# Down projections of a mixture of experts in three passes of rounded operands, split on GpSimd

### What does this kernel compute?

```python
gate, up = jnp.split(gate_up, 2, axis=-1)
gate = jnp.minimum(gate, SWIGLU_LIMIT)
up = jnp.clip(up, -SWIGLU_LIMIT, SWIGLU_LIMIT)
act = (up + 1.0) * gate * jax.nn.sigmoid(SWIGLU_ALPHA * gate)
out = jnp.einsum('nei,edi->ned', act, down_proj) + down_proj_bias
y = jnp.einsum('ned,ne->nd', out, combine.astype(out.dtype))
...
x = x + attention(xn) + ffn(xn)
```

### What does the change do?

The weighed activations and the down weights are split in a rounded high part and a low rest, and each down becomes three rounded passes. GpSimd makes the product (`scale`), the rounded copy (`round_off`; in the first tile ScalarE makes it, `round_aw`) and the rest (`split_aw`). The down weights are split once, by ScalarE and GpSimd. The downs trail by 6 chunks. The clip and the normalisation on VectorE change from an instruction with constant operands to one with a second tensor operand. To make room several buffers share memory (attn with xn, attn_t with xn_rev, qk with u_buf, the comparisons with attn), u_buf has 3 slots, and the bias of the downs goes with the scaled weights. Late downs are placed anew.

```diff
-LAG = 9
+LAG = 6
-SU_SLOTS, AW_SLOTS, P_SLOTS = 4, 9, 12
+SU_SLOTS, U_SLOTS, RAW_SLOTS, AW_SLOTS, P_SLOTS = 4, 3, 2, 6, 12
...
             def down(k):
                 if k == 0:
                     pr.fill(Y)
-                    nc.tensor.matmul(Y.ps[:], dn_bias[:], comb_t[:], start=True, stop=False)
+                    nc.tensor.matmul(Y.ps[:], dn_bias[:], comb_scaled, start=True, stop=False)
                 pe.wait_ge(weighted, weighted_n.step())
-                nc.tensor.matmul(Y.ps[:], dn_t[:, k, :], aw_buf[:, k % AW_SLOTS, :], start=False, stop=False).then_inc(slot_free, 1)
+                hi, lo = aw_hi[:, k % AW_SLOTS, :], aw_lo[:, k % AW_SLOTS, :]
+                nc.tensor.matmul(Y.ps[:], dn_lo[:, k, :], hi, start=False, stop=False)
+                nc.tensor.matmul(Y.ps[:], dn_hi[:, k, :], lo, start=False, stop=False)
+                nc.tensor.matmul(Y.ps[:], dn_hi[:, k, :], hi, start=False, stop=False).then_inc(slot_free, 1)
...
             def gate_half(k):
                 n = act_n.step() - SU_SLOTS
-                weighted_n.step()
+                scaled_n.step()
                 if n > 0:
                     act.wait_ge(act_ready, n)
-                    act.wait_ge(weighted, n)
+                    act.wait_ge(scaled, n)
...
             def up_half(k):
                 col = 4 * (k // 2) + k % 2
+                if act_n.now() > U_SLOTS:
+                    act.wait_ge(act_ready, act_n.now() - U_SLOTS)
...
+            def round_aw(k):
+                act.wait_ge(scaled, k + 1)
+                act.wait_ge(slot_free, k + 1)
+                nc.scalar.copy(aw_hi[:, k % AW_SLOTS, :], aw_raw[:, k % RAW_SLOTS, :]).then_inc(aw_rounded, 1)
...
             def normalise():
                 dve.wait_ge(rstd_ready, rstd_n.step())
                 for q in range(TILES):
-                    i = nc.vector.tensor_scalar(xn[:, q, :], x_in[:, q, :], mean_var[:, q, 0:1], rstd[:, q:q + 1],
-                                                ALU.subtract, ALU.mult)
+                    i = nc.vector.scalar_tensor_tensor(xn[:, q, :], x_in[:, q, :], mean_var[:, q, 0:1],
+                                                       rstd[:, q:q + 1].broadcast_to([P, P]), ALU.subtract, ALU.mult)
...
             def clip_up(k):
...
-                u = u_buf[:, k % SU_SLOTS, :]
-                gives("clipped", nc.vector.tensor_scalar(u, u, LIMIT + 1.0, 1.0 - LIMIT, ALU.min, ALU.max))
+                u = u_buf[:, (k + 2) % U_SLOTS, :]
+                gives("clipped", nc.vector.scalar_tensor_tensor(u, u, LIMIT + 1.0, up_low[:].broadcast_to([P, T]), ALU.min, ALU.max))
...
-            def weigh(k):
+            def scale(k):
...
                 pool.wait_ge(act_ready, act_n.step())
-                pool.wait_ge(slot_free, free_n.step() + (2 if k < CHUNKS - AW_SLOTS else 0))
-                nc.gpsimd.tensor_tensor(aw_buf[:, k % AW_SLOTS, :], s_buf[:, k % SU_SLOTS, :], comb_all[:, k // 2, :],
-                                        ALU.mult).then_inc(weighted, 1)
+                if act_n.now() > RAW_SLOTS:
+                    pool.wait_ge(weighted, act_n.now() - RAW_SLOTS)
+                nc.gpsimd.tensor_tensor(aw_raw[:, k % RAW_SLOTS, :], s_buf[:, k % SU_SLOTS, :], comb_all[:, k // 2, :],
+                                        ALU.mult).then_inc(scaled, 1)
+
+            def round_off(k, t):
+                held = max(c for c in range(CHUNKS) if c % AW_SLOTS == k % AW_SLOTS)
+                used = CHUNKS * t + (k if k >= AW_SLOTS else AW_SLOTS - CHUNKS + held)
+                pool.wait_ge(scaled, act_n.now())
+                pool.wait_ge(slot_free, used + 1)
+                nc.gpsimd.tensor_copy(aw_hi[:, k % AW_SLOTS, :], aw_raw[:, k % RAW_SLOTS, :]).then_inc(aw_rounded, 1)
+
+            def split_aw(k):
+                pool.wait_ge(aw_rounded, hi_n.step())
+                nc.gpsimd.tensor_tensor(aw_lo[:, k % AW_SLOTS, :], aw_raw[:, k % RAW_SLOTS, :],
+                                        aw_hi[:, k % AW_SLOTS, :].bitcast(F32), ALU.subtract).then_inc(weighted, 1)
...
             def body(t, last):
                 for k in range(first_chunk(t) - 1, CHUNKS):
-                    weigh(k)
+                    scale(k)
+                    split_aw(k - 1)
+                    if t > 0 or k == 1:
+                        round_off(k, t)
...
                     for k in range(AHEAD - 1):
-                        weigh(k)
+                        scale(k)
+                        if k > 0:
+                            split_aw(k - 1)
+                        round_off(k, t + 1)
```

More of the change, by code:

```diff
@@ L89, in build_layer @@
         gu_lo = sb("gu_lo", [P, 4096], F32R)
-        dn_t = sb("dn_t", [P, CHUNKS, P])
+        dn_hi = sb("dn_hi", [P, CHUNKS, P], F32R)
+        dn_lo = sb("dn_lo", [P, CHUNKS, P], F32R)
         dn_bias = sb("dn_bias", [EXPERTS, P])
@@ L103, in build_layer @@
         minus_half = sb("minus_half", [P, TILES])
+        up_low = sb("up_low", [P, 1])
         x_in = sb("x_in", [P, TILES, P])
@@ L111, in build_layer @@
         xn = sb("xn", [P, TILES, P])
-        attn_t = sb("attn_t", [P, T])
         xn_t = sb("xn_t", [P, T])
@@ L129, in build_layer @@
         recip = sb("recip", [P, TILES, HEADS])
-        attn = sb("attn", [P, TILES, P])
+        attn = xn
         logits = sb("logits", [P, TILES, EXPERTS])
@@ L134, in build_layer @@
         top = sb("top", [P, TILES])
-        diff = sb("diff", [P, TILES * 64])
-        ahead = sb("ahead", [P, TILES * 64])
+        attn_flat = attn[:].rearrange("p q c -> p (q c)")
+        diff, ahead = attn_flat[:, 0:TILES * 64], attn_flat[:, TILES * 64:2 * TILES * 64]
         rank = sb("rank", [P, TILES * EXPERTS])
@@ L145, in build_layer @@
         s_buf = sb("s_buf", [P, SU_SLOTS, T])
-        u_buf = sb("u_buf", [P, SU_SLOTS, T])
-        aw_buf = sb("aw_buf", [P, AW_SLOTS, T])
+        u_buf = sb("u_buf", [P, U_SLOTS, T])
+        qk = u_buf[:, 0:2, :]
+        aw_hi = sb("aw_hi", [P, AW_SLOTS, T], F32R)
+        aw_lo = sb("aw_lo", [P, AW_SLOTS, T], F32R)
+        aw_raw = sb("aw_raw", [P, RAW_SLOTS, T])
+        dn_raw = heads_t[:, :, :].rearrange("p g c -> p (g c)")
+        dn_flat = [w[:].rearrange("p k c -> p (k c)") for w in (dn_hi, dn_lo)]
         gu_raw = probs[:, :, :].rearrange("p s c -> p (s c)")
-        wqk = aw_buf[:, 0, 0:2 * P].rearrange("p (w c) -> p w c", w=2)
-        onehot = aw_buf[0:BUCKETS, 1, 0:SPAN]
-        dist = aw_buf[0:HEADS, 3, 0:SPAN]
+        wqk = s_buf[:, 0, 0:2 * P].rearrange("p (w c) -> p w c", w=2)
+        onehot = s_buf[0:BUCKETS, 1, 0:SPAN]
+        dist = s_buf[0:HEADS, 3, 0:SPAN]
         dist_dram = nc.dram_tensor("dist_dram", [HEADS, SPAN], F32, kind="Internal")
@@ L173, in build_layer @@
         BANKS = [GATE, UP, *S, PV, Y, M0, M1]
-        loaded = {n: sem(n + "_loaded") for n in ("attn_w", "first", "router", "ffn_bias", "v_w", "late_w", "dn", "hot", "x", "x_res",
-                                                  *(f"gu{c}" for c in range(8)), *(f"bias{g}" for g in range(NG)))}
+        loaded = {n: sem(n + "_loaded") for n in ("attn_w", "first", "router", "ffn_bias", "v_w", "late_w", "wo", "hot", "x", "x_res",
+                                                  *(f"gu{c}" for c in range(8)), *(f"dn{c}" for c in range(4)), *(f"bias{g}" for g in range(NG)))}
         bias_whole = sem("bias_whole")
@@ L290, in store_combine @@
                 pr.wait(M1.free, pr.skip(M1))
-                if weighted_n.now() > 0:
-                    pr.wait(weighted, weighted_n.now())
+                if scaled_n.now() > 0:
+                    pr.wait(scaled, scaled_n.now())
                 sp.dma_start(comb_dram.ap(), comb_scaled).then_inc(comb_stored, 16)
@@ L313, in _ @@
             load_bias(2)
+            load("late_w", dn_bias[:], ins["dn_bias"])
+            for c in range(4):
+                load(f"dn{c}", dn_raw[:, 512 * c:512 * c + 512], ins["dn_t"].rearrange("p k c -> p (k c)")[:, 512 * c:512 * c + 512])
+            load_bias(3)
+            spread_combine(1)
             for c in range(6, 8):
                 load_gu(c)
[L316 to L320, removed]
+            load("wo", wo_t[:], ins["wo_t"])
             load("x_res", x_res[:], x_view[0])
@@ L350, in _ @@
             pr.skip(M0, 2)
-            weighted_n.step(AHEAD - 1)
+            scaled_n.step(AHEAD - 1)
             pr.skip(S[0])
@@ L545, in body @@
                     if t == 0 and k == LAG:
-                        pe.wait_ge(loaded["dn"], 16)
-                        pe.wait_ge(loaded["late_w"], 16 * 2)
+                        pe.wait_ge(dn_bias_ready, 1)
+                        pe.wait_ge(dn_split, 4)
                     if k >= LAG:
@@ L576, in body @@
                         weigh_values(grp - 1, 0)
-                    if grp == 0:
-                        down(next(late))
                     if grp == 5:
@@ L592, in body @@
                     project_v()
-                down(next(late))
                 weigh_values(7, 0)
```

(89 more changed lines are left out.)

18 lines of the change are left out of this document (9 added, 9 removed).

### What does the profiler show before the change?

How to read it: one execution, slowest core, us unless ns; L and a number is a source line. 1 busy time by engine, 2 the same in 40 slices (tenths; PEclk the granted TensorE clock), 3 DMA queues, 4 the chain that set the end, 5 groups by cost and what they waited for, 6 DMA issues and landing times.

```text
span 637.2 us, 10123 instructions
## 1 busy us (share of the span) xinstructions
PE 595.5 (93%) x3596; PEld 345.6 (54%) x3596; DVE 494.6 (78%) x1050; ACT 460.9 (72%) x709; POOL 224.9 (35%) x189
## 2 busy tenths in 40 slices
PE   5889999999999999899998999989999999989996
PEld 3545555564565556555565555655556555555553
DVE  4898876887688966888759887688868887578872
ACT  3767677877678677786778857787668877778663
POOL 5764323443143521534214332243324443053400
PEclk9999999999999999999999999999999999999999
DMA  6840015100340005200061000610024000520000
GB/s 196 288 184 1 3 30 206 48 2 2 123 147 13 4 1 201 82 1 4 1 232 50 2 3 10 223 50 2 2 86 164 17 2 2 174 92 1 3 2 16
DMA packets 27378, 42.56 MB, mean 67 GB/s; under 512 B 2504, under 2 KB 17920, under 8 KB 25152
## 3 DMA queue, kind: packets, MB, share of 16 engines
q1 hardware_dynamic: 27040, 41.77, 19.5%
q10 hardware_dynamic: 288, 0.16, 0.1%
HBM read 26.82 MB, written 2.25 MB: 46 GB/s over the span
## 4 chain that ended last, share of the span: by engine, by line
PE 80%; ACT 8%; DVE 6%; issue 3%; DMA 1%; SPq 0%; POOL 0%; ACTq 0%; DVEq 0%; POOLq 0%
PE y L426 19%; PE scores L458 8%; PE values_misc L470 8%; PE up L368 7%; PE gate L368 5%; PE up L370 4%; PE up L369 4%; PE scores L442 4%; PE gate L370 4%; PE gate L369 4%; PE values_misc L442 3%; PE values_misc L482 3%; ACT scores L638 2%; ACT u_buf L675 2%; DVE probs L907 2%
## 5 line engine op out<-in xcount | busy, mean ns | idle before, releaser
L1081 POOL TENSOR_TENSOR aw_buf<-s_buf,comb_all 128x512 f32<-128x512 f32 x128 | 168.4, 1316 | 274.0 <-DVE s_buf L893 166.7
L907 DVE TENSOR_TENSOR probs<-scores,bias 128x384 f32<-128x384 f32 x256 | 133.8, 550 | 41.8 <-PE scores L459 39.0
L426 PE MATMUL y<-aw_buf,dn_t 128*128 128x512 f32 x256 | 140.7, 631 | 0.0
L693 ACT ACTIVATE probs<-probs 128x768 f32<-128x768 f32 x128 | 106.0, 846 | 46.3 <-DVE probs L907 45.0
L669 ACT ACTIVATE s_buf<-gate,gate_bias 128x512 f32<-128x512 f32 x128 | 87.9, 687 | 35.9 <-PE gate L370 33.0
L675 ACT ACTIVATE u_buf<-up,up_bias 128x512 f32<-128x512 f32 x128 | 88.0, 688 | 29.3 <-PE up L370 28.1
L893 DVE SCALAR_TENSOR_TENSOR s_buf<-s_buf,u_buf 128x512 f32<-128x512 f32 x128 | 106.4, 831 | 2.6
L888 DVE TENSOR_SCALAR u_buf<-u_buf 128x512 f32<-128x512 f32 x128 | 72.8, 568 | 15.6 <-ACT u_buf L675 15.6
L368 PE MATMUL gate<-xn_hi,gu_lo 128*128 128x512 f32 x128 | 78.6, 614 | 4.7 <-ACT s_buf L669 3.9
L458 PEld LDWEIGHTS scores<-q_rows,k_rows 32*128 32x128 f32 x256 | 32.7, 182 | 66.4 <-issue 38.0
L458 PE MATMUL scores<-q_rows,k_rows 32*128 32x256 f32 x256 | 64.4, 380 | 3.5 <-DVE probs L907 1.6
(11 more groups left out here) (112 smaller groups left out, 819.3 us busy)
## 6 DMA issues: line engine op xcount, KB each, us to landing
comb_all<-comb_dram SPq DMA_DIRECT2D x16, 1024.0 KB, 6.1
q_rows<-qk_hi SPq DMA_DIRECT2D x16, 256.0 KB, 4.2
k_rows<-qk_hi SPq DMA_DIRECT2D x16, 256.0 KB, 4.3
x_in<-in_x SPq DMA_DIRECT2D x8, 256.0 KB, 3.2
probs<-in_gu_t SPq DMA_DIRECT2D x8, 256.0 KB, 5.5
bias<-dist_dram SPq DMA_DIRECT2D x4, 512.0 KB, 6.3
q_rows<-qk_lo SPq DMA_DIRECT2D x8, 256.0 KB, 4.3
k_rows<-qk_lo SPq DMA_DIRECT2D x8, 256.0 KB, 4.2
```

What stands on the lines that cost most here:

```text
L426: nc.tensor.matmul(Y.ps[:], dn_t[:, k, :], aw_buf[:, k % AW_SLOTS, :], start=False, stop=False).then_inc(slot_free, 1)
L693: nc.scalar.activation(p, p, ACT.Exp).then_inc(probs_ready, 1)
L907: nc.vector.tensor_tensor(probs[:, u % P_SLOTS, :], s.ps[:, 0:384], bias[:, h, :], ALU.add).then_inc(s.free, 1)
L1081: nc.gpsimd.tensor_tensor(aw_buf[:, k % AW_SLOTS, :], s_buf[:, k % SU_SLOTS, :], comb_all[:, k // 2, :], ALU.mult).then_inc(weighted, 1)
```

### How fast was the old version?

| | |
|---|---|
| time, median of 2 runs | 644.01 us (642.88 to 645.13) |
| profiled execution, its own time | 639.28 us |
| its span | 637.2 us |
| TensorE clock granted | 0.996 of full |
| TensorE busy | 595.5 us, 93% |
| VectorE busy | 494.6 us, 78% |
| ScalarE busy | 460.9 us, 72% |
| GpSimd busy | 224.9 us, 35% |
| float32 downs on TensorE (L426) | 140.7 us |
| GpSimd's multiplies (L1081) | x128, 168.4 us |
| VectorE's clip (L888) | x128, 72.8 us, mean 568 ns |
| VectorE's activate (L893) | x128, 106.4 us, mean 831 ns |

### Faster or slower?

Change in run time: +33.3%.

The changed kernel takes 857.68 us (median of 11 executions) where the kernel before took 641.88 us (10 executions): a ratio of 1.333, interval 1.326 to 1.341. It is slower by 216 us. The ratio is taken over the executions within 1.5% of the fastest of their kernel, so it is not quite that of the medians. The time of one execution goes with TensorE's granted clock: 846.77 us at a mean of 0.769 of full, 860.44 us, the profiled one, at 0.737. The kernel before ran at 0.996.

The account below looks back on a forecast made before the run. The prediction took turns of GpSimd and VectorE as the bound: 69 us a tile less 11 leaves 58 for 47, 9 to 11 us for each of eight tiles, about 75 us; it expected 712 us, between 665 and 755.

Parts of the forecast that it names:

- Three rounded passes save TensorE nearly nothing, 0 to 0.1 us a down: TensorE, 128 downs: three rounded passes in place of one float32 product save 0 to 0.1 us each, 13 us at most.
- GpSimd and VectorE take turns, 4.3 us a chunk: Each chunk: clip and activate cannot run beside GpSimd; its multiply, copy and subtraction plus their waits take 4.3 us.
- 9 to 11 us for each tile: Each of eight tiles: 58 us of turns for 47, so 9 to 11 us more, about 75 us in all.
- Three and a half chunks of GpSimd's part slip into the attention stage at no price: End of a tile's chunks: four activation buffers let this much of GpSimd's work move into the attention stage, taking off 11 us.
- The clock of 0.996 taken as given: TensorE, whole kernel: the prediction has no term for its granted clock and charges no time to it.

### Why was the prediction wrong?

**The main cause.** The largest part of the loss is TensorE's clock in the attention stage, which the prediction left out. A middle tile takes 26.5 us more: 10.0 in the gate stage and 16.5 in the attention stage (55.5 for 39.0). Of the 16.5, 3.7 are a gap in which TensorE sits idle; with that gap filled with useless products the stage took 42.4 us in a tile that kept the full clock, so the other 13 us are the clock, which is at 0.50 for some 40 us of the stage. Over the seven such stages that is some 91 of 221 us, beside 60 us for six gate stages and 26 for the gaps. TensorE has so little to spare there (busy 38.05 of 39.02 us before) that two parts of the change each cost clock. With only the three rounded passes put into the kernel before (with other weights), it took 725.39 us beside 638.45, and a fourth, useless pass brought it back to 649.80: what cost the time is that TensorE was given less work. With only the new order (trail of 6, late downs placed anew) it took 673.58 beside 645.43, 5.8 us of it a wait for the down weights at the start. The gate stage's 10 us are the turns of GpSimd and VectorE: without GpSimd's copy and subtraction the changed kernel took 772.39 us instead of 857.68, and its gate stage 38 us instead of 47.

**Three rounded passes save TensorE nearly nothing, 0 to 0.1 us a down.** Mis-sized: back to back they take 0.70 us, the float32 product 0.87. And the sign of the consequence was wrong. The prediction entered what TensorE saves as zero or a gain. In the attention stage, a saving of 0.17 us a down opened a gap of 0.63 us ahead of the third scores product, the clock fell, and the stage went from 39 to 50 to 53 us.

**GpSimd and VectorE take turns, 4.3 us a chunk.** Right in kind, and near in size: 3.94 us in the trace. GpSimd's copy and subtraction are held by the turns too (1.07 us where the copy takes 0.61 alone, 1.72 for 1.26). VectorE's clip with its constant as a second tensor waits as the activate does: it starts 0.85 us before GpSimd's multiply ends and ends 0.55 us after it (270.06 to 271.46, multiply until 270.91). The old clip, with constants only, was not free of GpSimd either: in the kernel before, one that began at 262.33 beside a multiply from 261.89 to 263.17 took 1.13 us where it takes 0.42 alone. The Trainium skill, "SBUF — State Buffer", section "Who interferes with whom", states that a VectorE instruction with two SBUF inputs contends with a GpSimd instruction that reads SBUF; the trace of the changed kernel agrees, for an input that is one column repeated too.

**9 to 11 us for each tile.** Right for the gate stage: 10.0 us. It came by luck from two errors that cancelled: the turns of sixteen chunks come to 63 us where 69 were forecast, and 5.4 us of them slipped out of the stage where the forecast had 11.

**Three and a half chunks of GpSimd's part slip into the attention stage at no price.** This step failed. What slips is done in turns with VectorE's last clips and activates: four of them take 5.4 us (292.87 to 298.26), the first bias sums begin 5.7 us behind the transposition where it was 2.3, and TensorE waits 3.70 us for them. In the kernel before, its waits of this kind add up to 1.6 us over the whole run, after the change to 30.7.

**The clock of 0.996 taken as given.** The prediction has no term for the clock and gives no reason for leaving it out; this step did most to put the time outside the range, at 13 us for each of seven stages. The clock was a result of how the attention stage was filled, and the change emptied it on three sides: shorter downs, three downs fewer, late bias sums. With a gap of 3.5 us put into the kernel before, and nothing else, the clock fell too, but in six of eight tiles it was back within 5.5 us, behind two float32 downs, and the stage took some 44.8 us; in the first and the last tile it stayed down. With the change in full but each down one float32 product it did not come back, and the kernel took 858.92 us. The Trainium skill, "TensorE: Matmul & The Clock Gate", section "What's actually happening", says that the throttled state is the default and activity releases it. The runs agree as far as that goes: 649.80 us with more passes, 725.39 with fewer. But in the changed kernel the clock was at 0.50 from 310 to 320 us with TensorE busy for 10.00 of 10 us.

**What stays open.** With float32 downs, the new order and GpSimd's product alone the changed kernel took 740 to 762 us, 67 to 88 more than the new order alone in the kernel before. The slower clip (0.68 us where it was 0.42 when nothing blocks it) and the shared buffers differ; which of them it is was not run. The traces point to the clip: in one tile that lost the clock VectorE's bias sums begin 3.3 us after the transposition, for 2.2 with the new order alone, and TensorE waits 1.00 us for them; two clips at 0.26 us more each are half of that delay. Nor is it shown what decides whether the clock falls, or comes back, behind a given wait: in the run with the gap filled it held behind a wait of 0.84 us in one tile and fell behind one of 0.86 in the next. It was also not run whether the whole change would pay with the attention stage filled: with products put into the long gap alone the clock held in three tiles of seven, and the kernel took 812.98 us.

### What carries over to other kernels?

When TensorE's clock is at full speed before a change, ask what keeps it there: a stage of many small products with TensorE just busy can lose the clock because of a change that gives TensorE less to do. Then price that stage at both clocks. Before moving work to GpSimd, add up its instructions and all VectorE instructions with two SBUF inputs as one queue, and follow what the last of that queue holds up behind the stage.

### What did the hardware show that was not expected?

A fourth pass that computes nothing of use made a kernel faster by 75 us (725.39 to 649.80). At half clock the attention stage of the changed kernel shows TensorE busy (50.5 of 55.5 us) and the clock still stays there for some 40 us, until 9 us before the output projection; a gap of only 0.63 us stood ahead of such a fall when the rounded passes were put in alone. And the same stage of the same program, a tile apart, ran at full clock (42.4 us) and at a mean of 0.71 (53.2 us).
